# The softplus sum of each later half as two identity matmuls into PSUM, a reworked routing front, and preparation pieces one block later

## The edit

In the 14 later halves the addition of the logarithm and the relu part leaves VectorE. TensorE adds the two through products with the identity into PSUM bank 6, at the last quad of each fourth block, and ScalarE reads the soft clamp's input from that bank at the same place, where it used to do it two blocks later out of SBUF. The two input pieces and the norm piece are placed one block later in the scan. In the front, the memsets of the state ring and window no longer wait for the routing, as the routing's temporaries lie elsewhere (four of them on `wp`, so that the second load of rows waits for the routing); the copy of the one-hot is gone, and the rank products run for each of the two choices, the first as soon as that choice is made.

```diff
-        at2 = [hr_at]
+        at2 = [hr_at + RING * P + BLK * NG * WIN]
-        ohb = lay(NE * 2 * JT).rearrange("p (e k j) -> p e k j", e=NE, k=2)
-        ohf = lay(NE * 2 * JT).rearrange("p (e k j) -> p e k j", e=NE, k=2)
+        ohf = wp.rearrange("p k d -> p (k d)")[:, 0:512].rearrange("p (e k j) -> p e k j", e=NE, k=2)
...
-            for table, pieces, lo_, hi_ in ((sum_at, 1, 4 * h - 9, 4 * h - 7), (input_at, 2, 4 * h - 6, 4 * h - 4), (norm_at, 1, 4 * h - 3, 4 * h - 1)):
+            for table, pieces, lo_, hi_ in ((input_at, 2, 4 * h - 5, 4 * h - 3), (norm_at, 1, 4 * h - 2, 4 * h)):
...
             load_rows(0)
-            load_rows(1)
             sp.wait_ge(route_ready, 1)
-            for n in range(2, 6):
+            for n in range(1, 6):
                 load_rows(n)
...
             g.memset(sv, 1.0).then_inc(init_win, 1)
-            pool.wait_ge(route_ready, 1)
             g.memset(hr, 0.0).then_inc(h_ready, 1)
...
-                hop(v.tensor_tensor(ohf[:, :, k, :], iom, eix[:, k, :].unsqueeze(1).broadcast_to([P, NE, JT]), ALU.is_equal))
+                v.tensor_tensor(ohf[:, :, k, :], iom, eix[:, k, :].unsqueeze(1).broadcast_to([P, NE, JT]), ALU.is_equal).then_inc(rt_in, 1)
...
-            v.tensor_copy(ohb, ohf).then_inc(rt_in, 1)
...
-                    if step in sum_at:
-                        add_all_logs(sum_at[step][0])
-                    elif step in input_at:
+                    if step in input_at:
                         half_scan_input(*input_at[step])
...
-                a.activation(stage[:, h % 2, 0, :], stage[:, h % 2, 0, :], ACT.Tanh, bias=dtbias[:, :],
+                a.activation(stage[:, h % 2, 0, :], stage[:, h % 2, 0, :] if h < 2 else ps[6][:, :], ACT.Tanh, bias=dtbias[:, :],
...
+                    if blk % 4 == 0 and q == QPB - 1 and blk // 4 + 2 < HALVES:
+                        soft_clamp(blk // 4 + 2)
...
-                if blk % 4 == 2 and blk // 4 + 2 < HALVES:
-                    soft_clamp(blk // 4 + 2)
...
+            def sum_of_logs(h):
+
+                pe.wait_ge(sp_half, h + 1)
+                t.matmul(ps[6][:, :], ident[:, :], relh, start=True, stop=False)
+                t.matmul(ps[6][:, :], ident[:, :], stage[:, h % 2, 0, :], start=False, stop=True).then_inc(sp_ready, 4)
...
-            pe.wait_ge(rt_in, 1)
-            flat = ohb.rearrange("p e k j -> p (e k j)")
-            t.matmul(ps[7][:, :], lows, flat, start=True, stop=True)
-            t.matmul(ps[6][:, :], ones[:, :], flat, start=True, stop=True).then_inc(rank_ps, 1)
+            for k in range(2):
+                pe.wait_ge(rt_in, k + 1)
+                for weights, bank in ((lows, 7), (ones[:, :], 6)):
+                    last = t.matmul(ps[bank][:, :].rearrange("p (e k j) -> p e k j", e=NE, k=2)[:, :, k, :], weights, ohf[:, :, k, :],
+                                    start=True, stop=True)
+            last.then_inc(rank_ps, 1)
...
+                    if blk % 4 == 0 and q == 3:
+                        h = blk // 4 + 2
...
+                        elif blk % 4 == 0 and q == 3:
+                            sum_of_logs(h)
+                            waiting = [th_ready, h + 1]
```

More of the change, by code:

```diff
@@ L160, in build @@
         tmp = lay(NE * JT).rearrange("p (e j) -> p e j", e=NE)
-        ohb = lay(NE * 2 * JT).rearrange("p (e k j) -> p e k j", e=NE, k=2)
-        ohf = lay(NE * 2 * JT).rearrange("p (e k j) -> p e k j", e=NE, k=2)
-        tot = lay(NE * 2 * JT).rearrange("p (e k j) -> p e k j", e=NE, k=2)
-        inc = lay(NE * 2 * JT).rearrange("p (e k j) -> p e k j", e=NE, k=2)
-        keepm = lay(NE * 2 * JT).rearrange("p (e k j) -> p e k j", e=NE, k=2)
+        ohf = wp.rearrange("p k d -> p (k d)")[:, 0:512].rearrange("p (e k j) -> p e k j", e=NE, k=2)
+        tot = wp.rearrange("p k d -> p (k d)")[:, 512:1024].rearrange("p (e k j) -> p e k j", e=NE, k=2)
+        inc = wp.rearrange("p k d -> p (k d)")[:, 1024:1536].rearrange("p (e k j) -> p e k j", e=NE, k=2)
+        keepm = wp.rearrange("p k d -> p (k d)")[:, 1536:2048].rearrange("p (e k j) -> p e k j", e=NE, k=2)
         lows = lay(P)
@@ L170, in build @@
         keep = lay(2 * JT).rearrange("p (k j) -> p k j", k=2)
-        rank_i = lay(2 * JT).bitcast(i32).rearrange("p (k j) -> p k j", k=2)
-        lo_i = lay(2 * JT).bitcast(i32).rearrange("p (k j) -> p k j", k=2)
-        hi_i = lay(2 * JT).bitcast(i32).rearrange("p (k j) -> p k j", k=2)
         rowid_i = lay(2 * JT).bitcast(i32).rearrange("p (k j) -> p k j", k=2)
@@ L233, in build @@
         rt_in = sem("rt_in")
+        rt_out = sem("rt_out")
         rank_ps = sem("rank_ps")
@@ L329, in build @@
         delayed = sorted(k + 1 for k in at_step)
-        sum_at, input_at, norm_at = {}, {}, {}
+        input_at, norm_at = {}, {}
         for h in range(2, HALVES):
-            for table, pieces, lo_, hi_ in ((sum_at, 1, 4 * h - 9, 4 * h - 7), (input_at, 2, 4 * h - 6, 4 * h - 4), (norm_at, 1, 4 * h - 3, 4 * h - 1)):
+            for table, pieces, lo_, hi_ in ((input_at, 2, 4 * h - 5, 4 * h - 3), (norm_at, 1, 4 * h - 2, 4 * h)):
                 lo_, hi_ = max(lo_ * BLK + 3, BLK + 2), max(hi_ * BLK, 2 * BLK)
-                free_ = [k for k in delayed if lo_ <= k < hi_ and k not in sum_at and k not in input_at and k not in norm_at]
-                spare = [k for k in range(lo_, hi_) if k not in free_ and k not in sum_at and k not in input_at and k not in norm_at]
+                free_ = [k for k in delayed if lo_ <= k < hi_ and k not in input_at and k not in norm_at]
+                spare = [k for k in range(lo_, hi_) if k not in free_ and k not in input_at and k not in norm_at]
                 chosen = sorted((free_ + spare)[:pieces])
@@ L618, in add_logs @@
                 v.tensor_tensor(part, part, relh[:, c * P:(c + 1) * P], ALU.add).then_inc(sp_ready, 1)
-            def add_all_logs(h):
-                dve.wait_ge(sp_half, h + 1)
-                v.tensor_tensor(stage[:, h % 2, 0, :], stage[:, h % 2, 0, :], relh, ALU.add).then_inc(sp_ready, 4)
             def half_scan_input(h, k):
@@ L687, in _ @@
                 hop(v.tensor_reduce(out=eix[:, k, :], in_=tmp.rearrange("p e j -> p j e"), axis=AX.X, op=ALU.min))
-                hop(v.tensor_tensor(ohf[:, :, k, :], iom, eix[:, k, :].unsqueeze(1).broadcast_to([P, NE, JT]), ALU.is_equal))
+                v.tensor_tensor(ohf[:, :, k, :], iom, eix[:, k, :].unsqueeze(1).broadcast_to([P, NE, JT]), ALU.is_equal).then_inc(rt_in, 1)
                 if k == 0:
+                    dve.wait_ge(rt_in, 1)
                     hop(v.scalar_tensor_tensor(lgw, ohf[:, :, 0, :], -3e38, lg, ALU.mult, ALU.add))
             v.tensor_tensor(pw[:, 0, :], top[:, 1, :], top[:, 0, :], ALU.subtract).then_inc(gap_ready, 1)
-            v.tensor_copy(ohb, ohf).then_inc(rt_in, 1)
             for h in range(2):
@@ L714, in _ @@
             hop(v.tensor_scalar(rank, rank, nowhere, None, ALU.add))
-            v.tensor_copy(slot_of[:, :, :], rank).then_inc(rt_in, 1)
+            v.tensor_copy(slot_of[:, :, :], rank).then_inc(rt_out, 1)
             v.tensor_tensor(wsel[:, :, :], pw[:, 2:4, :], keep, ALU.mult).then_inc(route_ready, 1)
@@ L1129, in _ @@
             turn_inputs(0, 0).then_inc(x_ps, 1)
-            waiting = [rt_in, 2]
+            waiting = [rt_out, 1]
             def after_evictions():
```

## The program it belongs to

```
dt   = soft_clamp(softplus(x @ Wdt.T + bdt), 0.001, 0.1, 0.5)   # softplus(z) = relu(z) + log(1 + exp(-|z|))
dA   = exp(soft_clamp(dt[..., None] * A, -8, 8, 0.5));  dB = dt[..., None] * B_param
def step(h, inp):                                  # 1024 steps, batch 4, state 256 x 16
    h = dAt * h + dBt * xt[..., None]
    h = h * minimum(20 / (norm(h) + 1e-8), 1)      # norm over channels and states
    return h, einsum('bdn,bn->bd', h, Ct) + Dp * xt
# s: the scan over layernorm(x); beside it, on the same rows, a mixture of 8 experts, top 2, capacity 1280:
logits = xt @ w_g; top 2; rank of each row in its expert; gather; gelu(up) ; down; weighted return
out = x + s * silu(moe)
```

## Baseline

| | |
|---|---|
| median of 3 runs | 1767.44 us |
| the profiled execution, own time | 1766.3 us |
| its span in the trace | 1764.2 us |
| VectorE busy | 1550.5 us (88%) |
| TensorE busy, matmuls | 1302.9 us (74%) |
| ScalarE busy | 1227.6 us (70%) |
| GpSimd busy | 770.1 us (44%) |
| share of VectorE in the chain that ended last | 47% |
| share of TensorE, ScalarE | 23%, 9% |

### Its profile

How to read it: one execution, slowest core, us unless ns; L and a number is a source line. 1 busy time by engine, 2 the same in 40 slices (tenths; PEclk the granted TensorE clock), 3 DMA queues, 4 the chain that set the end, 5 groups by cost and what they waited for, 6 DMA issues and landing times.

```text
span 1764.2 us, 33864 instructions
## 1 busy us (share of the span) xinstructions
PE 1302.9 (74%) x9352; PEld 1143.0 (65%) x9352; DVE 1550.5 (88%) x9455; ACT 1227.6 (70%) x3152; POOL 770.1 (44%) x1254
## 2 busy tenths in 40 slices
PE   5674434389879797987979797987979697835661
PEld 5553433378768686876868686876868586734551
DVE  6588888888979998997989899998989799997778
ACT  4587547388687887868687877878787777746451
POOL 3146666533434343433434343343434344468842
PEclk8577767699999898988989899998999899967885
DMA  9921111200111020111102002011101110012245
GB/s 335 340 92 49 46 43 42 96 25 24 41 55 37 25 71 24 37 59 31 31 17 91 18 26 71 27 41 34 55 24 49 40 31 19 19 34 73 75 126 195
DMA packets 95533, 113.29 MB, mean 64 GB/s; under 512 B 8432, under 2 KB 85360, under 8 KB 95344
## 3 DMA queue, kind: packets, MB, share of 16 engines
q1 hardware_dynamic: 87696, 94.13, 16.6%
q0 software_dynamic: 6144, 16.79, 3.0%
q10 hardware_dynamic: 1504, 0.22, 0.1%
HBM read 60.91 MB, written 50.20 MB: 63 GB/s over the span
## 4 chain that ended last, share of the span: by engine, by line
DVE 47%; PE 23%; ACT 9%; issue 8%; POOL 8%; DMA 3%; POOLq 0%; SPq 0%; DVEq 0%; ACTq 0%
DVE arena L756 10%; DVE arena L733 8%; DVE arena L745 7%; DVE arena L741 7%; DVE arena L727 7%; DVE arena L760 4%; PE ps L1213 4%; PE ps L1197 4%; POOL arena L536 4%; ACT arena L875 4%; PE ps L1185 4%; POOL xg L515 3%; PE ps L1160 3%; PE ps L1179 2%; DVE arena L730 2%
## 5 line engine op out<-in xcount | busy, mean ns | idle before, releaser
L536 POOL TENSOR_TENSOR arena<-arena,neghalf 128x1 f32<-128x1 f32 x1025 | 591.7, 577 | 881.1 <-DVE arena L730 812.0
L756 DVE SCALAR_TENSOR_TENSOR arena<-arena 128x128 f32<-128x128 f32 x1024 | 362.6, 354 | 53.3 <-POOL arena L536 53.1
L1185 PE MATMUL ps<-arena,pick 128*128 128x128 f32 x2048 | 306.7, 298 | 39.5 <-ACT arena L971 20.1
L1185 PEld LDWEIGHTS ps<-arena,pick 128*128 128x128 f32 x2048 | 285.1, 214 | 51.3 <-ACT arena L971 38.2
L971 ACT ACTIVATE arena<-ps,arena 128x128 f32<-128x128 f32 x1024 | 292.2, 377 | 35.1 <-PE ps L1185 34.7
L1179 PE MATMUL ps<-ident,arena 128*128 128x128 f32 x1024 | 211.8, 335 | 136.9 <-ACT arena L875 132.0
L1197 PE MATMUL ps<-arena,wf 128*128 128x256 f32 x1280 | 302.8, 387 | 8.1 <-issue 8.1
L741 DVE CUSTOM_DVE_ANT_0 arena<-arena 128x128 f32<-128x128 f32 x1024 | 294.2, 287 | 10.1 <-PE ps L1144 7.7
L1213 PE MATMUL ps<-wp,arena 128*128 128x256 f32 x1280 | 296.2, 385 | 5.4 <-ACT arena L979 5.1
L733 DVE CUSTOM_DVE_ANT_0 arena<-arena 128x128 f32<-128x128 f32 x1024 | 299.1, 292 | 0.0
L727 DVE TENSOR_TENSOR arena<-arena 128x128 f32<-128x128 f32 x1024 | 289.9, 283 | 4.5 <-POOLq L531 4.5
(11 more groups left out here) (147 smaller groups left out, 1380.3 us busy)
## 6 DMA issues: line engine op xcount, KB each, us to landing
xg<-zeros SPq DMA_DIRECT2D x10, 1024.0 KB, 9.1
xrow<-xg SPq DMA_DIRECT2D x40, 256.0 KB, 2.8
yg<-arena SPq DMA_DIRECT2D x40, 256.0 KB, 2.2
arena<-in_x SPq DMA_DIRECT2D x16, 512.0 KB, 9.3
wf<-in_c_fc SPq DMA_DIRECT2D x8, 1024.0 KB, 5.0
wp<-in_c_proj SPq DMA_DIRECT2D x8, 1024.0 KB, 5.9
arena<-dx SPq DMA_DIRECT2D x66, 64.0 KB, 2.3
ys<-arena SPq DMA_DIRECT2D x66, 64.0 KB
```

Source lines behind the costliest of these rows:

```text
L536: g.tensor_tensor(sv[:, slot, 1:2], mx, neghalf[:, 0:1], ALU.pow).then_inc(s_ready, 1)
L756: v.scalar_tensor_tensor(hr[:, slot, :], vv, sv[:, before, 1:2], ur[:, slot, :], ALU.mult, ALU.add)\
L1185: last = t.matmul(ps[2][:, j * P:(j + 1) * P], pick[:, q * QUAD + j, :], xin, start=True, stop=True)
```

## A guess before measuring

The prediction took the step-by-step recurrence on VectorE (88% busy) as the bound, with TensorE and ScalarE taking turns to prepare its inputs. Its terms, 35 + 12 - 10 + 6 = 43 us from 1767.4, gave 1724 us, range 1695 to 1748.

## On the chip

The edit saved 3.0% of the run time.

The kernel after took 1713.08 us (median of 4 runs, 1711.82 to 1714.24), 0.9697 of the time before, 95% interval 0.968 to 0.9714: about 54 us faster. The profiled execution has a span of 1710.9 us, against 1764.2.

What follows compares the result with a forecast made beforehand.

Steps and rivals of the forecast that it cites:

- this wait: VectorE in the scan, before the log addition: waits 70.1 us in 11 places for ScalarE's logarithm, said to leave its queue.
- The bound: Expert stage: stalls saved only up to ScalarE's own waits for the recurrence, 34.7 us, counted as 35.
- the rest of the scan: Scan outside the expert stage: the other 8.5 us of VectorE's stalls should come through.
- 3.5 us for the additions: Outside the expert stage: about 3.5 us of log additions leaving VectorE should come through.
- the charge of 10: TensorE's two added 512-column matmuls per half: 21 us in all, partly hidden behind ScalarE's work, 10 us charged.
- The estimate of 1.5 us a half: TensorE's added products: 1.5 us per half, estimated from 385 ns for a 256-column matmul.
- The front: Before the scan: earlier memsets and shorter routing, 6 us saved in all.
- 4 for the memsets: Before the scan: two memsets, the longer 3.51 us, no longer follow the routing; about 4 us saved.
- 2 for the routing: Before the scan: first choice's rank matmuls run during VectorE's work on the second, a copy goes; about 2 us.
- The other side: Bank held until the clamp and later pieces stop TensorE over 3 us a half beyond charge: about 1772 us; slower 0.05.
- The sum: Whole kernel: 35 + 12 - 10 + 6 = 43 us saved from 1767.4, giving 1724 us.

## Afterwards

### Why the prediction was right in direction and size, and which terms were off

**Main cause.** VectorE used to wait 70.1 us, in 11 places, for a logarithm that ScalarE had not yet written, and the change takes that meeting a block later. With only the places of the pieces moved a block later, and the addition still on VectorE, the kernel went from 1763.7 us to 1716.2, ratio 0.9728: 48 us of the 54 that the whole change brings. The prediction named this wait first, and that was right. It expected the gain from taking wait and addition off VectorE together; the runs show that the later place is what counts.

**What of the waits comes through.** The prediction held that TensorE and ScalarE would take over the pace once VectorE no longer stops, so that in the expert stage only as much would be saved as ScalarE itself had waited for the recurrence, 34.7 us between 440 and 1340 us, taken as 35, and 8.5 us outside. The mechanism is shown. After the change VectorE waits 46.7 us for inputs of the scan, and the share of VectorE in the chain that ended last falls from 47% to 9%. With three quarters of the decay exponentials of the later halves left out, these waits disappear and the time falls by 45.8 us. The bound held too: with the places moved alone, VectorE's waits between 440 and 1340 us fell from 54.4 to 20.9 us, so 33.5 were saved, and ScalarE no longer waited for the recurrence there.

The term that was mis-sized is the one for the rest of the scan: 8.5 us forecast, 19.1 measured. Behind 1340 us 7.7 were saved. Ahead of 440 us it was 11.4, and of that the prediction had counted nothing as outside the bound. One stall of 7.1 us, which ended at 403.8 us, had been put under the bound because it lies behind 400 us, while the slack had been read only from 440 us on; and 5.1 us in which VectorE waited for the soft clamp, until 372.6 us, were in no term. In all 52.6 us of waits were saved, where 43.5 were forecast.

TensorE, too, waited 25.7 us between 440 and 1340 us for ScalarE's windows in the kernel before and 4.5 after. That is no further slack to be added to ScalarE's 34.7. In nine of its 13 waits, 21.2 of the 25.7 us, ScalarE writes the windows right behind a wait of its own for the scan, so the windows are late by the same stop. In the longest case, below, TensorE's idle time up to 471.54 us lies over ScalarE's waits of 3.12 and 0.98 us and the writing of the windows. The first two rows are ScalarE's in the kernel before, the third TensorE's:

```profile
468.56 0.23 ACT L954 ACTIVATE arena<-be 128x32 f32<-128x32 f32 x1 [3.12 <-DVE arena L760]
469.78 1.71 ACT L925 ACTIVATE arena<-arena,winmask 128x16 f32<-128x16 f32 x8 [0.98 <-POOL arena L543]
```
```profile
471.54 0.80 PE L1140 MATMUL ps<-arena,ident 128*128 128x128 f32 x2 [4.69 <-ACT arena L925]
```

**What the addition costs on either engine.** The prediction charged 10 us of 21 for the products and credited 3.5 us for the additions, a net loss of 6.5. Measured, the net is 5.6 us of scan, against the kernel with only the places moved, and 5.4 against the whole change with the addition given back to VectorE at the later place. The two terms by themselves are not measured. In the expert stage VectorE waits for inputs anyway, so an addition of it may hide in a wait; of the 9.6 us of additions, anything from none to all can be what their leaving saved. The products and the clamp's new place then cost 5.6 to 15.2 us, and the charge of 10 lies within that. They take 1.71 us a half, 24 us; made twice, the kernel took 24 us longer by the ratios and 22.1 by the scan in the traces. So the first pair is hidden in part, and a second one almost not at all. The estimate of 1.5 us a half came near the measured 1.71 by luck: it took the 385 ns of one record for a product of 256 columns, but each product is two records, and 16 of them, 8 products, start within 3.46 us, which is 0.43 us a product.

So the part of the change that gives it its name brings nothing; with the sum on VectorE again the kernel took 1706.6 us, ratio 0.967 against 0.9697 and 0.9682 in two measurements of the whole change.

**The front.** Forecast 6 us, 4 for the memsets and 2 for the routing. The scan starts 6.1 us earlier: before the change it waited 4.5 us for the memsets behind the routing, and the routing itself ends 1.5 us earlier (its last instruction starts at 80.6 us instead of 82.1). The new front alone gave a ratio of 0.9953, 8 us with an interval of 6 to 11.

```profile
DVE arena L727 <- POOLq L531: 4.5, 1, 4.5
```

**The other side.** That TensorE would be held up by the bank kept until the clamp did not come about: the waits of TensorE between 440 and 1340 us name no clamp, and VectorE no longer waits for the clamp either (5.1 us before, none after).

**The sum.** Forecast 43 us, measured 54. By the traces: waits saved by the places 52.6 instead of 43.5, sum on TensorE -5.6 (scan 1598.8 to 1604.4) instead of -6.5, front 6.1 instead of 6; 53 us in all.

The Trainium skill, Perfetto Trace Analysis, section Identifying the Most-Contended Engine, advises to find the engine with the highest occupancy and to work on that one first. In this kernel that would be VectorE, 90% busy after the change, but leaving out work of ScalarE, 72% busy, gave 45.8 us. Its section Optimization Strategy asks for the gaps of the engine and for what blocks it in them. The runs here agree: VectorE's gaps before inputs were 46.7 us, and ScalarE's work left out took 45.8 us off the time.

### What to carry to other kernels

Before work is moved from a busy engine to another, look at what that engine waits for just before the work: here a shift by one block in a table gave 48 of 54 us, and the move itself nothing. When a stall of the first engine is removed, the engines that prepare for it take over; their own waits for the first engine say how much will come through (34.7 us read, 33.5 saved). Read them over the same stretch as the stalls, and count the stalls outside it apart: here the 9 us that the forecast of the waits missed lay there. Do not add the waits of two engines that wait at the same time. A short test is to leave out some of their work: if the first engine's waits go, they set the pace.

### What the runs showed of the hardware that was not expected

Adding two 128x512 fp32 tiles by two identity products took 1.71 us of TensorE at a granted clock of 1.00 (from 508.86 to 510.57 us), the level of 2.4 GHz, while one VectorE addition out of SBUF took 0.68 us (mean 684 ns). The durations of TensorE's records (about 0.6 us each, four of them) do not add up to what they cost in a row: their starts must be taken. Before the change the clamp that reads SBUF took 710 ns (median), after it the one that reads PSUM 682 ns, 28 ns less.

The table load of ScalarE took 1283 ns in the mean in the kernel after, 14 times at L817 and 13 times each at L863 and L967. The Trainium skill, ScalarE: Activation LUTs, section What ACT_TABLE_LOAD costs, gives about 1283 ns for the load; this trace agrees. The section adds a drain, for about 2.66 us a switch. The trace of the kernel after does not show it as idle time around the load of L863 at 476.83 us: the load starts 0.01 us behind the end of the activation ahead of it (476.54 + 0.28, then 476.83 us), and the next activation starts 0.02 us behind its end, at 478.13 us.
